# A four-layer graph network on one core: block passes of twenty sets a step, and normalisations shared with ScalarE

### Which function is being tuned?

```python
def reference(x, src, dst, edge_attr_32, edge_attr_96, edge_weight, ...):
    edge_index = jnp.stack([src, dst])
    h = jnp.maximum(_layernorm(x, axis=-1), 0.0)
    x = x + _L0_gnn_ref(h, edge_index, edge_weight, ...)   # h@W, weighted sum over edges, +bias, layernorm*gamma+beta
    h = jnp.maximum(_layernorm(x, axis=-1), 0.0)
    x = x + _L1_gnn_ref(h, edge_index, ...)                # twice: h@W, sum over edges and loops, +b, tanh, layernorm*g+be
    h = jnp.maximum(_layernorm(x, axis=-1), 0.0)
    x = x + _L2_gnn_ref(h, edge_index, edge_attr_32, ...)  # gated message MLP, sum, update MLP, layernorm
    h = jnp.maximum(_layernorm(x, axis=-1), 0.0)
    x = x + _L3_gnn_ref(h, edge_attr_96, ...)              # gelu(x@W), product with bases, sum, MLP
    return x

def _layer(h, src, dst, norm, n_nodes, W, b, g, be):       # of layer 1
    h = h @ W
    msg = h[src] * norm[:, None]
    h = jax.ops.segment_sum(msg, dst, num_segments=n_nodes) + b
    h = jnp.tanh(h)
    mu = jnp.mean(h, axis=-1, keepdims=True)
    var = jnp.mean(jnp.square(h - mu), axis=-1, keepdims=True)
    h = (h - mu) * jax.lax.rsqrt(var + LN_EPS)
    return h * g + be
```

### What does the change do?

A block pass has ten steps of twenty sets, where it had twenty steps of ten. A matmul then has 400 moving columns where it had 200, and there are half as many. The ring of block buffers in SBUF has three buffers of twenty sets where it had five of ten. The first columns of the sets of a step come out of a table with one entry a set, with a multi-register load for each step, where two of them were packed in a word, with five loads and ten unpackings a step. In the four normalisations with gain and offset, VectorE does its two fused operations on ten tiles of 25; ScalarE scales and centres the other fifteen, and VectorE applies gain and offset to these with two wide operations. UNTIL is set anew: the tail of layer 0 has 23 edge tiles to scatter (29 before), the first pass 58 (58), the middle of layer 1 has 21 (30), the second pass 58 (58), the tail of layer 1 has 34 (37), and the rest, 420 (402), is left to the message pass of layer 2.

```diff
-STEP = 10
-STEP_RING = 5
+STEP = 20
+STEP_RING = 3
...
+        step_i = sb("step_i", [1, STEPS, STEP + -STEP % 4], I32)
...
-        def normalize(dve, link, src, gain, offset, to, offset_ready=None):
+        OWN_TILES = 10
+
+        def normalize(dve, link, src, gain, offset, to, centre_ready, centred, offset_ready=None):
 
-            for c in range(C):
+            nc.vector.tensor_tensor(shift[:], neg_mean[:], rstd[:], ALU.mult).then_inc(centre_ready, 1)
+            for c in range(OWN_TILES):
                 last = nc.vector.scalar_tensor_tensor(out=t[:, c, :], in0=src[:, c, :], scalar=neg_mean[:, c:c + 1],
                                                       in1=gain[:], op0=ALU.add, op1=ALU.mult)
             link(last)
             if offset_ready is not None:
                 dve.wait_ge(offset_ready, 1)
-            for c in range(C):
+            for c in range(OWN_TILES):
                 last = nc.vector.scalar_tensor_tensor(out=to[:, c, :], in0=t[:, c, :], scalar=rstd[:, c:c + 1],
-                                                      in1=offset(c), op0=ALU.mult, op1=ALU.add)
-            link(last)
+                                                      in1=offset(slice(c, c + 1))[:, 0], op0=ALU.mult, op1=ALU.add)
+            rest = slice(OWN_TILES, C)
+            dve.wait_ge(centred, 1)
+            link(nc.vector.tensor_tensor(t[:, rest, :], t[:, rest, :],
+                                         gain[:].unsqueeze(1).to_broadcast([PN, C - OWN_TILES, F]), ALU.mult))
+            link(nc.vector.tensor_tensor(to[:, rest, :], t[:, rest, :], offset(rest), ALU.add))
+
+        def centre_act(act, src, centre_ready, centred):
+
+            act.wait_ge(centre_ready, 1)
+            for c in range(OWN_TILES, C):
+                last = nc.scalar.activation(t[:, c, :], src[:, c, :], ACT.Identity, bias=shift[:, c:c + 1],
+                                            scale=rstd[:, c:c + 1])
+            last.then_inc(centred, 1)
...
+        def step_nodes(i):
+
+            return nc.values_load_multi_w_load_instructions(step_i[0:1, i, 0:STEP], engines=[mybir.EngineType.DVE],
+                                                            min_val=0, max_val=N)[1]
...
+            nc.vector.tensor_copy(step_i[:, :, 0:STEP], t_base[0:1, :].rearrange("p (i k) -> p i k", k=STEP))
...
                         for i in range(STEPS):
-                            firsts = [n for m in range(STEP // 2) for n in set_nodes(dve, i * STEP // 2 + m)]
+                            firsts = step_nodes(i)
...
                         root(act, var_ready, std_ready, 0)
...
+                        centre_act(act, t, centre_ready, centred)
...
-        UNTIL = (186, 215, 273, 303, 361, 398)
+        UNTIL = (186, 209, 267, 288, 346, 380)
```

More of the change, by code:

```diff
@@ L1461, in l0_tail @@
             with signals("s_proj", "s_steps", "s_var", "s_std", "s_h", "s_turned", "s_deg", "s_sdeg",
-                         "s_wturn", "s_wtaken", "s_wprod", "s_beta", "s_scale", "s_stored") as S:
+                         "s_wturn", "s_wtaken", "s_wprod", "s_beta", "s_scale", "s_stored", "s_centre", "s_centred") as S:
                 (projected, steps, var_ready, std_ready, h_ready, turn_done, deg_ready, sdeg, w_turned,
-                 w_taken, w_product, beta_ready, scale_ready, stored) = S
+                 w_taken, w_product, beta_ready, scale_ready, stored, centre_ready, centred) = S
                 with nc.Block() as block:
@@ L1510, in _ @@
                         link(nc.vector.reciprocal(dis[:], std_deg[:]))
-                        normalize(dve, link, t, L0_gamma, lambda c: x_beta[:, c, :], x, beta_ready)
+                        normalize(dve, link, t, L0_gamma, lambda tiles: x_beta[:, tiles, :], x, centre_ready, centred,
+                                  beta_ready)
                         statistics(dve, link, lambda c: x[:, c, :], var_ready, std_ready, 1)
@@ L1536, in l1_tail @@
         def l1_tail(dve, link, k, projected, var_ready, std_ready, z_ready, tanh_done, gain, offset, to,
-                    offset_ready=None):
+                    centre_ready, centred, offset_ready=None):
             for b in range(BANKS):
@@ L1547, in l1_tail @@
                        lambda b: dve.wait_ge(tanh_done, b + 1))
-            normalize(dve, link, h, gain, offset, to, offset_ready)
+            normalize(dve, link, h, gain, offset, to, centre_ready, centred, offset_ready)
         def l1_middle(step_blocks, first_tile, end_tile, scatter):
-            with signals("s_proj", "s_steps", "s_var", "s_std", "s_h", "s_turned", "s_z", "s_tanh", "s_stored") as S:
-                projected, steps, var_ready, std_ready, h_ready, turn_done, z_ready, tanh_done, stored = S
+            with signals("s_proj", "s_steps", "s_var", "s_std", "s_h", "s_turned", "s_z", "s_tanh", "s_stored",
+                         "s_centre", "s_centred") as S:
+                (projected, steps, var_ready, std_ready, h_ready, turn_done, z_ready, tanh_done, stored, centre_ready,
+                 centred) = S
                 with nc.Block() as block:
@@ L1564, in _ @@
                         root(act, var_ready, std_ready, 0)
+                        centre_act(act, h, centre_ready, centred)
                         take_turned(act, aggT, turn_done)
@@ L1570, in _ @@
                         l1_tail(dve, link, 0, projected, var_ready, std_ready, z_ready, tanh_done, L1_g_scaled,
-                                lambda c: L1_be_scaled[:], t)
+                                lambda tiles: L1_be_scaled[:].unsqueeze(1).to_broadcast(
+                                    [PN, tiles.stop - tiles.start, F]), t, centre_ready, centred)
                         nc.vector.tensor_tensor(h[:], t[:], per_node(dis), ALU.mult).then_inc(h_ready, 1)
@@ L1620, in l1_tail_all @@
             with signals("s_proj", "s_steps", "s_var", "s_std", "s_h", "s_turned", "s_z", "s_tanh", "s_feat", "s_pre",
-                         "s_even", "s_odd", "s_beta", "s_scale", "s_stored", "s_ones") as S:
+                         "s_even", "s_odd", "s_beta", "s_scale", "s_stored", "s_ones", "s_centre", "s_centred") as S:
                 (projected, steps, var_ready, std_ready, h_ready, turn_done, z_ready, tanh_done, feat_ready, pre_done,
-                 even_taken, odd_taken, beta_ready, scale_ready, stored, ones_ready) = S
+                 even_taken, odd_taken, beta_ready, scale_ready, stored, ones_ready, centre_ready, centred) = S
                 with nc.Block() as block:
@@ L1673, in _ @@
                         l1_tail(dve, link, 1, projected, var_ready, std_ready, z_ready, tanh_done, L1_g[1],
-                                lambda c: x_beta[:, c, :], x, beta_ready)
+                                lambda tiles: x_beta[:, tiles, :], x, centre_ready, centred, beta_ready)
                         statistics(dve, link, lambda c: x[:, c, :], var_ready, std_ready, 1)
@@ L1702, in l2_tail @@
             with signals("s_hid", "s_hidt", "s_proj", "s_steps", "s_var", "s_std", "s_h", "s_turned",
-                         "s_feat", "s_pre", "s_gelu", "s_tab", "s_beta", "s_scale", "s_stored", "s_ones") as S:
+                         "s_feat", "s_pre", "s_gelu", "s_tab", "s_beta", "s_scale", "s_stored", "s_ones", "s_centre",
+                         "s_centred") as S:
                 (hid_done, hid_taken, projected, steps, var_ready, std_ready, h_ready, turn_done,
-                 feat_ready, pre_done, gelu_done, table_ready, beta_ready, scale_ready, stored, ones_ready) = S
+                 feat_ready, pre_done, gelu_done, table_ready, beta_ready, scale_ready, stored, ones_ready, centre_ready,
+                 centred) = S
                 with nc.Block() as block:
@@ L1746, in _ @@
                         statistics(dve, link, lambda c: t[:, c, :], var_ready, std_ready, 0, summed_bank)
-                        normalize(dve, link, t, L2_g, lambda c: x_beta[:, c, :], x, beta_ready)
+                        normalize(dve, link, t, L2_g, lambda tiles: x_beta[:, tiles, :], x, centre_ready, centred,
+                                  beta_ready)
                         statistics(dve, link, lambda c: x[:, c, :], var_ready, std_ready, 1)
```

### Where does the old version spend its time?

One profiled execution on the slowest core, in us unless ns is written; L12 is line 12 of the kernel. 1 busy time (PEld: TensorE's weight loads), 2 busy tenths in 40 slices (PEclk: granted clock), 3 DMA queues, 4 the chain that ended last, 5 costly groups with the idle time before them and its releaser, 6 DMA issues. The chain is left out here.

```text
span 2051.8 us, 50956 instructions
## 1 busy us (share of the span) xinstructions
PE 1722.7 (84%) x18502; PEld 1561.2 (76%) x18502; DVE 1535.5 (75%) x3770; ACT 810.7 (40%) x1703; POOL 1065.2 (52%) x997
## 2 busy tenths in 40 slices
PE   1699999999739629724999999999999549999996
PEld 0588888888639529723888888888888349999995
DVE  7988889797553353371888888888888549999992
ACT  0677777777220010022566656666555120000001
POOL 3218888888577277367777777777740200000000
PEclk9899999999769859956999999999999659999995
DMA  2757787777539348415999898999973029999980
GB/s 69 272 231 263 287 294 277 282 289 280 209 102 384 131 181 333 186 45 171 286 289 293 283 282 294 282 281 288 295 229 115 0 93 370 388 372 383 378 308 27
DMA packets 154635, 503.72 MB, mean 245 GB/s; under 512 B 32531, under 2 KB 32531, under 8 KB 142986
## 3 DMA queue, kind: packets, MB, share of 16 engines
q1 hardware_dynamic: 114084, 329.77, 47.2%
q0 software_dynamic: 32368, 106.55, 14.8%
q10 hardware_dynamic: 7920, 64.00, 8.0%
HBM read 341.59 MB, written 158.62 MB: 244 GB/s over the span
## 5 line engine op out<-in xcount | busy, mean ns | idle before, releaser
L1049 POOL DMA_INDIRECT slots<-row_stage,rows_i x800 | 957.3, 1197 | 284.1 <-issue 225.9
L2021 ACT ACTIVATE m_both<-ps,unpower 128x1536 f32<-128x1536 f32 x147 | 226.6, 1541 | 52.8 <-PE ps L1952 52.8
L1285 PE MATMUL ps<-hot_cd,hot_src 125*128 125x300 f16 (+2 forms) x800 | 222.2, 278 | 19.3 <-DVE hot_low L1147 19.0
L1965 PE MATMUL ps<-t,m_both 128*97 128x80 f32 x2350 | 234.8, 253 | 2.3 <-DVE t L2076 2.3
L2167 PE MATMUL ps<-p_hot,p_msg 128*96 128x80 f32 x2350 | 228.5, 250 | 4.5 <-DVE p_msg L2204 4.5
L1965 PEld LDWEIGHTS ps<-t,m_both 128*97 128x97 f32 x2350 | 213.2, 166 | 11.8 <-DVE t L2076 2.4
L1289 PE MATMUL ps<-hot_cd,hot_low 125*128 125x300 f16 (+2 forms) x800 | 221.7, 277 | 0.0
L1287 PE MATMUL ps<-hot_cd,hot_high 125*128 125x300 f16 (+2 forms) x800 | 221.7, 277 | 0.0
L1952 PE MATMUL ps<-store,m_sel 125*128 125x192 f16 x2350 | 220.7, 247 | 0.0
L2167 PEld LDWEIGHTS ps<-p_hot,p_msg 128*96 128x96 f32 x2350 | 212.0, 165 | 6.0 <-issue 3.7
L1952 PEld LDWEIGHTS ps<-store,m_sel 125*128 125x128 f16 x2350 | 187.4, 98 | 33.4 <-issue 33.3
(11 more groups left out here) (271 smaller groups left out, 2748.4 us busy)
## 6 DMA issues: line engine op xcount, KB each, us to landing
slots<-clear SPq DMA_DIRECT2D x147, 520.0 KB, 5.1
pairs<-slots SPq DMA_DIRECT2D x108, 520.0 KB, 6.3
row_stage<-in_edge_rows POOLq DMA_DIRECT2D x46, 1105.0 KB
m_rows<-slots SPq DMA_DIRECT2D x93, 520.0 KB
p_rows<-slots SPq DMA_DIRECT2D x93, 520.0 KB, 6.3
m_src<-src_rows SPq DMA_DIRECT2D x147, 256.0 KB
p_src<-src_rows SPq DMA_DIRECT2D x147, 256.0 KB
step_blocks<-blocks ACTq DMA_DIRECT2D x30, 1250.0 KB, 8.8
```

The costliest lines, as they stand in the source:

```text
L1049: pool.indirect_dma_start(slots, bass.IndirectOffsetOnAxis(ap=rows_i[:, j:j + 1], axis=0), row_stage[s % 2][:, k, :], None).then_inc(scatt ...
L1285: pe.matmul(window(bank), hot_src[r][:, k, :], cells, start=(k == COVER[0]), stop=(k == COVER[-1]))
L1965: mm = pe.matmul(ps[0:F1, SCATTER_BANK + s % 2, 0:WIN_PART], both[i % 3][:, k, 0, :], hot[i % 3][:, k, :], start=(c == 0), stop=(c == C - 1))
L2021: nc.scalar.activation(both[i % 3][:].rearrange("p (q g) b f -> p q (g b) f", g=2)[:, :, :, 0:F], ps[:, 0:Q, 0:4 * F].rearrange("p q (g f) ...
```

### What were the times without the change?

| | before |
|---|---|
| time, median of 3 runs | 2052.1 us |
| profiled execution, its own time | 2053.44 us |
| its span | 2051.8 us |
| granted TensorE clock, mean | 0.909 of full speed |
| TensorE matmul busy | 1722.7 us (84%) |
| VectorE busy | 1535.5 us (75%) |
| ScalarE busy | 810.7 us (40%) |
| GpSimd busy | 1065.2 us (52%) |
| DMA, mean | 245 GB/s |

### What happened to the run time?

New time over old: 0.9746, so faster.

The changed kernel takes 1999.46 us, the median of four runs (1996.48 to 2002.19), beside 2051.97 us for the one before: a ratio of 0.9746, with a 95% interval of 0.9727 to 0.9766, or 52.5 us less. The profiled execution took 2002.19 us with a span of 2000.6 us, so the two traces differ by 51.2 us, and they are compared stage by stage here.

The account below looks back on a forecast made before the run. It took nearly balanced VectorE and TensorE to bound the block passes, GpSimd's scatters the tail of layer 0. Savings of 24 + 7.6 + 10.5 + 7.4, about 49 us, less a few for larger preloads, gave 2005 us, range 1992 to 2022.

Parts of the forecast that it names:

- Two block passes, 12 us less each: Both block passes: one load replaces ten, VectorE drops behind TensorE, each pass falls from 109.3 to 97 us, 24 in both.
- nearly balanced: Block pass before the change: VectorE needs 5.1 us a step of ten sets, TensorE 4.9 us.
- 182 ns for 400 columns: TensorE in the block passes: a matmul of 400 columns takes 182 ns, so a step takes 9.1 us.
- 11 us for the first step: Start of a block pass: the first step runs partly at the low clock and takes 11 us.
- Six tiles fewer give 7.6 us, nine give 10 to 11.: Tail of layer 0 and middle of layer 1: fewer GpSimd scatters at 1.27 us each save 7.6 and 10 to 11 us.
- Each normalisation sheds 3.7 us, which counts in the tails of layers 1 and 2.: VectorE's shorter sweeps save about 3.7 us a normalisation, 7.4 us together in the tails of layers 1 and 2.
- The 18 tiles moved to the message pass are free.: Message pass of layer 2: the 18 edge tiles moved there should add no time.
- The other side: Block passes: slow loads in the three-buffer ring make later steps wait 6 to 8 us, giving 2068 us; slower had chance 0.03.

### Why was the prediction right in its total and wrong in its parts?

The forecast was 2005 us, within 1992 to 2022, by a sum of about 49 us less a few; 1999.46 us were measured, 52.5 us less. The direction and the total held. Of the parts, the block passes were put twice too high and the three tails too low (21.8 us counted, 39.0 measured). That the total came out close is luck: the two errors nearly cancelled.

**The main cause.** GpSimd's scatter of edge tiles set the end of three stages: the tail of layer 0, the middle and the tail of layer 1. They shrank by 13.4, 16.4 and 9.2 us, 39.0 of the 51.2 us between the traces. With the old numbers of tiles put back in the changed kernel, they grew by 28.4 us and the kernel took 2029.45 us. With the normalisation by VectorE alone put back, they grew by 10.8 us and it took 2013.21 us. The two add up to 39.2 us. Part of the second sum, 2.6 us in each of the first two stages, is VectorE's own shorter path. So of the 39 us some 34 are GpSimd's.

**"Two block passes, 12 us less each": the failed step.** It said that one load for twenty sets needs "a few" us and that VectorE drops behind TensorE. In the trace a step of VectorE has about 7.2 us without a counted operation beside 2.7 us of adds, 9.95 us together, so it went on setting the pace, and the passes lost 6.6 and 5.0 us. The load itself needs only 1.35 to 1.78 us. The term left out was the forty register instructions that follow it, a fused operation and an assertion for each of the twenty values, 5.5 us. With no register work left inside the steps (the sums of later steps then go to other places), the step fell to 8.6 us, the passes to 91.4 and 89.3 us and the kernel to 1977.65 us: in the traces the register work cost 28 us. The price went with the values, not with the loads. Whether the assertions or the operations before them could be left out was not tried.

**TensorE and VectorE "nearly balanced", 182 ns for 400 columns, 11 us for the first step.** The first 223 matmuls were read as 98.7 ns each, with 15 ns of overhead. But they include the start at half the clock (0.50 granted for the first 4.8 us). At the full granted clock the kernel before shows 87.1 ns:

```profile
611.77 40.43 PE L1420 MATMUL ps<-step_blocks,store 125*96 125x200 f16 x464
```

That is 4.4 us a step of ten sets beside VectorE's 5.1, so TensorE was well ahead already, and 400 columns took 172 ns, twice that less 1%. Over the whole pass, slow start included, it was 176 ns, and the first add came 10.6 us after the first matmul. These sizes were near and did not matter, since TensorE finished near 677 us of a pass that lasted until 692. The twenty-set steps and the three buffers gave nothing by themselves: with the old packed loads in the changed kernel the passes were 109.9 and 111.4 us, beside 110.0 and 110.3 before, and the kernel took 2014.3 us. The 11.6 us that the passes did lose came from the adds, 2.71 us a step where they are 3.82 us with unpackings between them, less 0.5 us that the new loads with their register instructions cost more.

**"Six tiles fewer give 7.6 us, nine give 10 to 11."** That GpSimd ended the tail of layer 0 was read rightly, and the middle of layer 1 behaved alike. But 13.4 and 16.4 us were lost. After the change both stages end on ScalarE's copies, with TensorE 0.7 us behind; before, 10.8 and 13.9 us more than that were spent waiting for GpSimd. The price of 1.27 us a tile was too low for a stretch in which some scatters take 3.7 to 4.7 us, held by VectorE's long sweeps, and the shorter normalisation was counted only where it shortened VectorE's own path. It shortened GpSimd's too: with the old normalisation put back, scatters of 3.7 to 4.3 us were back in all three stages. With the two sweeps of the kernel before merely cut in five by waits, and nothing else changed, it took 2037.49 us beside 2054.62 us.

**"Each normalisation sheds 3.7 us, which counts in the tails of layers 1 and 2."** It sheds 2.6 us (11.7 to 9.1): each sweep of ten takes 2.38 us and each wide operation 1.66, a little more than forecast, and VectorE waits 0.84 us for ScalarE. The tail of layer 2 and what follows it went from 436.1 to 433.5 us. In the tail of layer 1 the assumption failed that VectorE ends it: GpSimd did (its last scatter ended at 948.3 us, VectorE at 943.6), and 9.2 us went where 3.7 were counted.

**"The 18 tiles moved to the message pass are free."** The rest of the program took 1096.4 us, 1096.0 before. Within it the tail of layer 2 lost 2.6 us and the message pass gained 3.0. But the rest ranged from 1091.1 to 1097.5 us over three kernels with the old shares and from 1090.6 to 1096.4 us over four with the new ones, so no cost can be seen and one of a few us can't be excluded.

**The other side did not come.** The three-buffer ring was feared to make steps wait for loads that take 30 us. A load landed 12.9 us after its issue (median). Without the register loads TensorE ran a step in 8.6 us on the same ring, so the loads kept up. The time given for that side, 2068 us, does not follow from its own terms: passes 30 us longer each and the other terms kept would make about 2087.

### What carries over to other kernels?

When a stage ends in a barrier, write down when each engine is done with it, side engines too; here background work worth moving was visible as the gap between the end of the last other engine (ScalarE, at 591.7 us) and TensorE's start at 603.2 us. Price "issue" time on an engine that loads addresses by the values it loads and by what follows each value, and don't count on a merged load before the whole sequence is timed. And when two engines overlap, look for single instructions several times their usual length, and for what the other engine does at that moment: a short wait in a long run of VectorE operations was worth 17 us.

### What did the runs show of the hardware?

- A GpSimd indirect DMA instruction takes 0.97 us, but 3.7 to 4.7 us in all twelve cases where it began 1.9 to 3.0 us into a VectorE run of 25 operations with two SBUF inputs (5.8 us); up to 1.5 us into the run it took 0.96 to 1.10 us; with a wait after every fifth operation it took 0.95 to 1.07 us inside the sweeps of all three stages. The Trainium skill, SBUF — State Buffer, section "Who interferes with whom", infers that such two-input operations leave descriptor generation alone; these scatters were held all the same, and the measurement decides. Which access of the scatter is held, the read of its indices or the writing of descriptors, no run here shows. The hold lasts over many VectorE operations, of 0.23 us each, until a gap comes.
- One load of twenty values into VectorE's registers took 1.35 to 1.78 us, ten loads of one packed word about 0.34 us each. Each value then cost 0.275 us in a fused register operation and an assertion. For a step of twenty sets that is about 7.2 us in all, beside 6.7 us for ten loads of packed pairs, whose ten unpackings and longer address operations cost a further 1.1 us among the adds.
- At the full granted clock, matmuls of 400 half-precision columns with a weight load each ran at 172 ns, those of 200 columns at 87.1 ns. So doubling the columns saved only 1% of TensorE's time.
